# Four transformer layers on eight cores: loads held behind the first weights, window weights packed later, three key stacks read by ScalarE

## The chip, the cores and the metric

The kernel runs on the 8 cores of one Trainium2 chip. Every core runs the same program on its own 128 query tokens (two batch elements, four quarters of 512 tokens each), and no core talks to another. The time is the device time of the slowest core, in microseconds. The profile is one profiled execution, taken of all eight cores; its page shows core 4, the slowest.

## The reference

`reference()` chains four layers on x (2 x 512 x 128, 16 heads of 8). What is computed:

```python
x = L0(x)  # x += gate * self_attention(mod(ln(x)));  x += cross_attention(x, ctx) + ...;  x += gate * mlp_gelu(mod(ln(x)))
x = L1(x)  # shifted windows of 64; cross attention that keeps the 16 largest scores of 77; SwiGLU
x = L2(x)  # rotary self attention under a block mask; cross attention under a mask; gelu MLP
x = L3(x)  # x + cross_attention(ada_ln(x), ada_ln(ctx)) @ Wp + bp
```

In each attention the scores of a query are shifted by their maximum (the top-k one keeps 16 of them), exponentiated and summed with the values; `ada` is the product of the conditioning vector with a wide matrix and gives every shift, scale and gate.

## The kernel before

The work is cut into stages: SELF0, CROSS0 (layer 0), WINDOW, TOPK16 (layer 1), SELF2, CROSS2 (layer 2), CROSS3 (layer 3). In the first four the 512 tokens that a core needs as keys are split over four streams of 128 tokens, written (stage, stream); from SELF2's scores on only stream 0, the core's own tokens, goes on. Streams 1 to 3 give SELF2 just their keys and values.

A stage consists of named pieces, each of which fills one PSUM bank on TensorE and has it emptied by VectorE (DVE) or ScalarE (ACT): `hT` (transposed normed tokens), `q`, `k`, `v`, `mx` (one maximum in SELF0: TensorE L1596, DVE L1385), `m` and `mT` (the maxima as rows, placed among the queries by a small DMA, L821), `tk` (scores and their minimum or top values: TensorE L1608, L1618, L1633; DVE L1394; ScalarE's exponential L1113), `ex` (scores or probabilities transposed, then copied to SBUF: ScalarE L995 or L997, DVE L1271), `pv` (values summed), `save`, `oT`, `onT`, `proj`, `ha`, `hb`, `down`. Pieces outside the stages are `mod` 0 to 3 (the columns of ada's product, L1506), `gate` 0 and 1 (its rows, L1711, which GpSimd multiplies into the raw matrices, L954 and L956), `cn`, `cnx`, `cT`, `ck`, `cv` and `kb` (the context: variance, normed form, transposes, keys, values, keys spread by head) and `wcols`. At wcols, GpSimd makes two tables of bias rows (L925), scales a column (L930), waits for the last weight transfer and packs the window's query and key weights (L933); TensorE turns the bias rows to columns with four products (L1691), DVE copies them (L1363, L1364). What first uses them is WINDOW.

Which engine empties a piece is fixed by `reader` and, for `ex`, by the bit masks `EX_ON_V` (one mask of blocks per stage and stream). The order on each engine is a table written out: `TAKEN` has one string for each of TensorE, DVE, ScalarE and GpSimd, in which each letter takes the next piece of one of 18 queues that this engine has a part in (letters a to d: ordinary pieces of streams 0 to 3, e to h: maxima, i to l: `tk`, m to p: `ex` and sums, q: the list `ASIDE`, r: the stacks of SELF0). `BANK_DIGITS` gives each piece one of six banks, `FILL_DIGITS` the columns of filler products (L1487) ahead of it on TensorE, in steps of 128. `LOAD_LATER` tells after how many pieces ScalarE loads the next table of functions (L979). Engines obey these orders strictly: a piece that waits holds up all behind it on its engine.

At the start, SyncE issues the loads in one row (L803 to L815): half of X, columns, ada's first piece (128 KB), the first weights (`W[:, 0:W_FIRST]`, 192 KB: q0, k0, v0), the rest of ada (1664 KB), vrows, the context weights Wc, rows, the raw matrices Wg, a second piece of W, a mask, the rotary table, and the rest of W (1920 KB). It waits for nothing between them. The first chain of work is: norm of X, `mod` 0, transposes, hT on ScalarE (L1047), then q and k of SELF0 (L1563, which waits for the first weights), their split into three bf16 parts (L1014, L1281, L1019, L1288), the stacks (L1526, L1028, L1030) and `mx`. V is made at L1556 and gets its bias out of vrows on DVE (L1360).

Before SELF2's scores, each stream's keys are rotated, split into three bf16 parts on DVE (L1187, L1188, L1241, L1242, L1247, L1248) and stacked in two halves (`kstack` 0 and 1, TensorE L1534). ScalarE copies half 0 (L1034), DVE half 1 (L1294); the queries' halves are copied at L1040 (ScalarE) and L1299 (DVE). The first scores wait for all of them (`stacks_placed`).

Of the kernel before, what the change touches and what calls it, by code (L numbers as in the profile page):

```python
# [292 lines left out]
ASIDE = [("v", BOTH), ("mod", 1), ("mod", 2), ("mod", 3), ("wcols",), ("cn",), ("cnx",), ("cT",), ("ck",), ("kb", 0), ("cv",), ("kb", 1), ("kb", 2), ("kb", 3)] \  # L293
    + [("gate", i) for i in range(NGB)]
# [98 lines left out]
def banks_of(pieces, digits):  # L393

    last, out = {}, {}
    for x, digit in zip(pieces, "".join(digits)):
# [15 lines left out]
    ("eeggggeeqqeeggqgggeeeqqqgeegegqfqeeeeeqeqqffhhggggggfffffafhhaahhhhfffihiihifchmmccffffhhfhahkkh"
     "khhkoaoaoocbccbbdaajjddjjccanniiiinnlllmmlpbappaabbdkkddkkoiociddcicciblllibkkdlkjjkdjbjddnankoo"
     "aablbbclccljjljlajjcadaccaddcbaaabbaaccdcabdcdabdbcbddddbbbbadbiiiiimiimimiiiimmiiimmimmaaaaaaii"
     "iimaaaaaaaaaaiiiimmaa"),
    ("rrrrrrrrrregrrrrmmqmmmmooooemmmmmmmmmmoogmooaoofooooaaooihoiiicmmnnnnppmcnnppcfnnakkknnhppknnnnp"
     "nnppnppopppcppabpcabcbdjajaajjdiidiilnllmlcpabcpcadkkabkkdidobicdiddmmciclllmkpmbkbblkpjpjmdjjka"
     "dndoobolacabblljppccjljnpnpjpndnnabdcdbbdcbaadbiiiiimiimiiiiiiimmmmmiimmaiiiimmmmmaaaaaiiiimmmma"),
# [2 lines left out]
BANK_DIGITS = [
    "012345012345012530412530412531042104253014235042315031520452310425310425310243510245310425301425",
    "134012340123540213504215340241503203401325143052145320154320541325014352420143203124150241350410",
    "235410321504231542015342402414021543103210543542315023410251304230531053425143215405143054301205",
    "435235210523430545153043204310542354213541234051051024320342150431250431205412304150234152351435",
    "1405124031524031253420153425041250312504312504312504312504312504312504312",
]
FILL_DIGITS = [
    "000000010000000000000000000000000010110000000000000430000000000000000000000000000000000000000000",
    "000000010000000000001000000200000030010000000000000000000000000000000300000000000000000000000000",  # L430
    "0000002020002200043000010031202010002010004200000000000014000220080000c0410150450500081260030402",
# [1503 lines left out]
```

## Time and profile before

| | us |
|---|---|
| median of 3 runs | 271.67 (271.32 to 272.0) |
| profiled execution | 272.64 |
| span of its slowest core (core 4) | 270.9 |
| spans of its other cores | 266.7 to 270.5 |
| busy, core 4: TensorE, DVE, ScalarE, GpSimd | 245.9, 210.5, 192.5, 92.6 |

A span is the time from a core's first to its last instruction. TensorE's busy time contains 45.8 us of filler products, which keep its clock up. "PEclk" is the share of full clock that was granted. All cores follow one order, so that the same instruction can be looked up on each of them and the times compared.

### The profile page before, as it was taken

To read this page: it belongs to the slowest core of one execution; us is meant where nothing else is said; L and a number is where in the kernel's file an instruction comes from. 1 tells how busy PE (TensorE), PEld (TensorE's weight loads), DVE (VectorE), ACT (ScalarE), POOL (GpSimd) and SP (SyncE) were. 2 spreads that over 40 slices of the span, in tenths; PEclk is the share of its full clock that TensorE was granted. 3 is DMA by queue.
4 is the path that set the end of the run, shared out by engine and by line. 5 is a ranking of instruction groups with operands and counts; after the bars stand their busy time and mean duration, and the time that the engine had idled before them with its cause. 6 is when DMAs were issued, how large, how long until landed. Compare 5 with 4: busy or idle time off the path is not lost.

```text
span 270.9 us, 7941 instructions; the slowest of 8 cores (266.7 to 270.9 us)
## 1 busy us (share of the span) xinstructions
PE 245.9 (91%) x2873; PEld 165.9 (61%) x2894; DVE 210.5 (78%) x858; ACT 192.5 (71%) x542; POOL 92.6 (34%) x152
## 2 busy tenths in 40 slices
PE   6799979999999999999999999889999797889884
PEld 2346547666657777767655676457889575535542
DVE  5699966999985249779999999999799895353361
ACT  5562447878999889979999868998454486317342
POOL 4500027520304466043876476668421000000200
PEclk9999989999999999999999999999999999999999
DMA  6789800000000000000000000000000000000000
GB/s 137 227 264 314 293 3 2 3 4 3 5 3 5 2 0 2 2 4 4 0 2 2 2 2 1 2 2 1 2 4 0 2 0 2 2 0 1 4 0 10
DMA packets 2927, 8.97 MB, mean 33 GB/s; under 512 B 763, under 2 KB 1864, under 8 KB 2504
## 3 DMA queue, kind: packets, MB, share of 16 engines
q1 hardware_dynamic: 2384, 8.28, 9.9%
q8 instruction: 23, 0.38, 0.6%
q10 hardware_dynamic: 504, 0.18, 0.3%
q14 instruction: 16, 0.13, 0.2%
HBM read 8.34 MB, written 0.07 MB: 31 GB/s over the span
## 4 chain that ended last, share of the span: by engine, by line
PE 47%; DVE 25%; issue 13%; ACT 8%; POOL 6%; DVEq 0%; POOLq 0%; ACTq 0%
PE bank L1471 13%; PE outputs L1788 5%; DVE left L1414 4%; DVE left L1197 4%; PE bank L1727 3%; DVE top L1409 3%; DVE top L1417 3%; PE bank L1686 3%; PE bank L1487 2%; PE outputs L1807 2%; ACT PQ L1113 2%; PE bank L1633 2%; PE bank L1596 2%; PE bank L1673 2%; DVE mmax L1385 2%
## 5 line engine op out<-in xcount | busy, mean ns | idle before, releaser
L878 POOL TENSOR_TENSOR rstd<-veps,half_neg 128x1 f32<-128x1 f32 x27 | 15.2, 564 | 110.4 <-DVE veps L1183 110.4
L1487 PE MATMUL bank<-spread_out 128*128 128x512 bf16 (+3 forms) x181 | 45.8, 317 | 1.5 <-ACT PQ_others L1113 0.6
L1385 DVE TENSOR_REDUCE mmax<-bank 128x1 f32<-128x512 f32 x64 | 40.1, 682 | 1.8 <-PE bank L1596 1.7
L1113 ACT ACTIVATE PQ<-bank,shift 128x77 f32<-128x77 f32 (+2 forms) x80 | 25.4, 425 | 15.0 <-DVE shift L1394 14.6
L1113 ACT ACTIVATE PQ_others<-bank,shift 128x77 f32<-128x77 f32 (+1 forms) x144 | 34.0, 350 | 1.9 <-DVE left L1414 1.1
L1394 DVE TENSOR_REDUCE shift<-bank 128x4 f32<-128x308 f32 (+2 forms) x56 | 26.7, 517 | 5.2 <-PE bank L1633 3.0
L1487 PEld LDWEIGHTS bank<-spread_out 128*128 128x128 bf16 x196 | 18.9, 102 | 18.0 <-issue 8.1
L1271 DVE COPY PT<-bank 77x512 f32<-77x512 f32 (+1 forms) x33 | 22.0, 683 | 5.4 <-PE bank L1471 2.9
L995 ACT ACTIVATE PT<-bank 128x512 f32<-128x512 f32 x42 | 22.7, 609 | 4.1 <-PE bank L1727 3.9
L997 ACT ACTIVATE PT<-bank 77x512 f32<-77x512 f32 (+1 forms) x31 | 17.9, 599 | 5.1 <-PE bank L1471 5.0
L894 POOL TENSOR_SCALAR left<-left 128x308 f32<-128x308 f32 x16 | 15.7, 983 | 14.6 <-DVE left L1197 13.9
L1471 PE MATMUL bank<-ident,PQ 128*77 128x128 f32 (+1 forms) x136 | 19.5, 278 | 0.4 <-issue 0.2
L1471 PE MATMUL bank<-ident,PQ_others 128*77 128x128 f32 (+1 forms) x120 | 17.9, 278 | 1.7 <-POOL PQ_others L895 1.2
L1471 PEld LDWEIGHTS bank<-ident,PQ 128*77 128x77 f32 (+1 forms) x136 | 15.3, 144 | 4.7 <-issue 1.7
L1471 PE MATMUL bank<-ident,xhat 128*128 128x128 f32 x50 | 13.9, 299 | 3.5 <-DVE xhat L1224 1.6
L1633 PE MATMUL bank<-KCB,QC 32*128 32x308 f32 x80 | 16.1, 464 | 1.0 <-ACT QC L1078 0.8
L1431 DVE TENSOR_TENSOR X<-bank,X 128x128 f32<-128x128 f32 x28 | 8.1, 288 | 11.3 <-PE bank L1666 7.0
L979 ACT ACT_TABLE_LOAD x13 | 16.7, 1283 | 0.2
L883 POOL TENSOR_SCALAR xhat<-X,mv,rstd 128x128 f32<-128x128 f32 x20 | 16.1, 804 | 2.1
L1422 DVE RECIPROCAL rsum<-bank 128x16 f32<-128x16 f32 x19 | 4.8, 254 | 15.0 <-PE bank L1471 14.9
L1471 PEld LDWEIGHTS bank<-ident,PQ_others 128*77 128x77 f32 (+1 forms) x120 | 13.7, 146 | 4.4 <-POOL PQ_others L895 2.0
L1010 ACT COPY OG<-outputs 128x512 f32<-128x512 f32 (+1 forms) x22 | 11.9, 540 | 4.9 <-PE outputs L1794 2.4
(195 smaller groups left out, 587.5 us busy)
## 6 DMA issues: line engine op xcount, KB each, us to landing
W<-in_w SPq DMA_DIRECT2D x1, 1920.0 KB, 26.4
ada_then_heads<-in_ada SPq DMA_DIRECT2D x1, 1664.0 KB, 12.8
Wg<-in_raw SPq DMA_DIRECT2D x1, 1088.0 KB, 21.6
rows<-in_row SPq DMA_DIRECT2D x1, 896.0 KB, 19.4
context_then_hidden<-in_wc SPq DMA_DIRECT2D x1, 512.0 KB, 17.2
rope<-in_rope SPq DMA_DIRECT2D x1, 512.0 KB, 22.5
vrows<-in_vrow SPq DMA_DIRECT2D x1, 448.0 KB, 15.4
W<-in_w SPq DMA_DIRECT2D x1, 384.0 KB, 22.0
```

Of the source, the lines that this page charges most:

```text
L883: ins = pool.tensor_scalar(xhat[:, b, t, :], X[:, b * TH + t, :], mv[:, b, t, 0:1], rstd[:, b, t:t + 1], ALU.subtract, ALU.mult)
L894: link(pool.tensor_scalar(taken, taken, NEG, None, ALU.is_le))
L979: act.activation(unread[:, loads[0]:loads[0] + 1], col("cond"), function)
L995: act.activation(to, frm, ACT.Exp, scale=SCALE).then_inc(ready_by_scalar.sem, 1)
L997: act.activation(to, frm, ACT.Copy).then_inc(ready_by_scalar.sem, 1)
L1113: ins = act.activation(unturned(b, n)[:, k], src[:, k], ACT.Exp, bias=shift[:, b, n % kept, i:i + 1], scale=1.0 if s == TOPK16 else -1.0)
L1271: dve.tensor_copy(turned(x)[0:keys], bank(x)[0:keys, :])\
L1385: dve.tensor_reduce(mmax[:, b, t, h:h + 1], src[:, :], AX, ALU.max).then_inc(empty, 1)
L1394: found = dve.tensor_reduce(least, frm, AX, ALU.min)
L1471: return pe.matmul(to, frm, eye[0:n, 0:n], start=True, stop=True, is_transpose=True)
L1487: pe.matmul(to[:, 0:n], operands[:, 0:P], operands[:, 0:n], start=True, stop=True)
L1633: ins = pe.matmul(blocks, QC[r, b, 0:P], KCB[r, c, :, :], start=not masked, stop=True, skip_group_check=masked)
```

## The change

It does five things. SyncE waits for the first weights before it issues the rest of ada and everything behind it. `wcols` moves to the end of `ASIDE`: on GpSimd it now comes right after `gate` 1 (before: ahead of `cn`), on TensorE and DVE after the projections of CROSS0's streams 0 and 2 (before: after `mod` 3). The second halves of the key stacks of streams 1 to 3 in SELF2 are copied by ScalarE, so it copies both halves of three key stacks. Six `ex` copies go from DVE to ScalarE (one in WINDOW, one in TOPK16, four of SELF2's nine; CROSS3 keeps two on DVE, but another two blocks). And the order, bank, filler and table-load tables are new: 10 changes of ScalarE's table instead of 12, 72,704 filler columns instead of 72,320 outside the first ones. No arithmetic is changed.

```diff
-ASIDE = [("v", BOTH), ("mod", 1), ("mod", 2), ("mod", 3), ("wcols",), ("cn",), ("cnx",), ("cT",), ("ck",), ("kb", 0), ("cv",), ("kb", 1), ("kb", 2), ("kb", 3)] \
-    + [("gate", i) for i in range(NGB)]
+ASIDE = [("v", BOTH), ("mod", 1), ("mod", 2), ("mod", 3), ("cn",), ("cnx",), ("cT",), ("ck",), ("kb", 0), ("cv",), ("kb", 1), ("kb", 2), ("kb", 3)] \
+    + [("gate", i) for i in range(NGB)] + [("wcols",)]
...
-EX_ON_V = [[0, 0, 0, 0], [3, 15, 15, 13], [10, 14, 10, 0], [0, 0, 3, 0], [25529], [1], [5]]
+EX_ON_V = [[0, 0, 0, 0], [3, 15, 15, 13], [10, 12, 10, 0], [0, 0, 1, 0], [18506], [1], [3]]
...
     if x[0] in ("kstack", "qstack"):
-        return "V" if x[1][0] == SELF2 and x[2] else "S"
+        return "V" if x[1] == (SELF2, 0) and x[2] else "S"
...
-    ("reeggrrrggeeqqreeggrqeeggrrqrqrgeggeerreefgrrqeemmqeemmmmmqooooqqemmffmhhomgmmmggmmggmmmmmmooffm"
+    ("reeggrrrggeeqqreeggrqeeggrrrqregggrreeerrqfeemmqgemmmmmeeqooooqqemgfmhhmmoggmmmggmmmffmmmmmffffm"
...
-LOAD_LATER = [2, 2, 0, 0, 2, 1, 3, 0, 1, 0, 5, 0] * 99
+LOAD_LATER = [2, 1, 0, 0, 0, 0, 2, 0, 5, 0] * 99
...
             sp.dma_start(W[:, 0:W_FIRST], w_in[:, 0:W_FIRST]).then_inc(s_w0, 16)
+            sp.wait_ge(s_w0, 16)
             sp.dma_start(ada[:, ADA_SHIFT:], ada_in[:, ADA_SHIFT:]).then_inc(s_ada, 16)
```

## Rows read from the trace of the kernel before

**Rows 1.** Spans and clocks by core: span from first to last instruction, mean granted clock.
```profile
core 0: 267.3 us, clock 0.999
...
core 4: 270.9 us, clock 0.993
...
core 7: 266.7 us, clock 0.998
```

**Rows 2.** Timeline (start, length, engine, line, what): first L1608, cores 7 and 4.
```profile
209.51 0.38 PE L1608 MATMUL bank<-KS,QS 128*128 128x512 bf16 x1
...
213.69 0.38 PE L1608 MATMUL bank<-KS,QS 128*128 128x512 bf16 x1 [1.19 <-DVE KS L1294]
```

**Rows 3.** Timeline, L1563 on cores 7, 0, 4 and 3, in this order.
```profile
9.13 2.01 PE L1563 MATMUL bank<-hT,W 128*128 128x256 f32 x6 [0.22 <-ACT hT L1047]
...
9.80 2.01 PE L1563 MATMUL bank<-hT,W 128*128 128x256 f32 x6 [0.22 <-ACT hT L1047]
...
10.15 1.96 PE L1563 MATMUL bank<-hT,W 128*128 128x256 f32 x6 [1.16 <-DMA W<-in_w]
...
11.43 3.63 PE L1563 MATMUL bank<-hT,W 128*128 128x256 f32 x6 [2.40 <-DMA W<-in_w]
```

**Rows 4.** DMA issues (KB, us to landing): three of core 7, two of 3, one of 6.
```profile
ada_then_heads<-in_ada SPq DMA_DIRECT2D x1, 1664.0 KB, 10.5
vrows<-in_vrow SPq DMA_DIRECT2D x1, 448.0 KB, 11.1
...
W<-in_w SPq DMA_DIRECT2D x1, 192.0 KB, 4.4
...
ada_then_heads<-in_ada SPq DMA_DIRECT2D x1, 1664.0 KB, 13.7
...
W<-in_w SPq DMA_DIRECT2D x1, 192.0 KB, 9.1
...
vrows<-in_vrow SPq DMA_DIRECT2D x1, 448.0 KB, 16.7
```

**Rows 5.** Timeline, core 7: first mod 1 product and V's bias.
```profile
19.51 1.40 PE L1506 MATMUL bank<-acts,ada_then_heads 128*128 128x1 f32 x12
...
20.77 0.68 DVE L1360 TENSOR_TENSOR V<-bank,vrows 128x512 f32<-128x512 f32 x1
```

**Rows 6.** Core 4, timeline at the packing and context; then clock (.62) by stretch.
```profile
34.98 0.53 POOL L933 COPY W<-W 128x128 f32<-128x128 f32 x2 [23.39 <-DMA W<-in_w]
...
36.99 0.29 PE L1471 MATMUL bank<-ident,ctx 77*128 77x77 f32 x1 [1.71 <-DVE left L1234]
...
38.00:40.00 2.00, 1.99 (x16) 1.60 (x12) 1.83 (x4) 1.27 (x3) 0.00 (x0) 0.62 0.01 4
```

**Rows 7.** Core 4 by stretch: length; PE, PEld, DVE, ACT, POOL; clock, DMA, GB/s.
```profile
12.00:16.00 4.00, 2.78 (x12) 0.92 (x11) 3.50 (x6) 2.99 (x5) 0.00 (x0) 1.00 0.38 148
```

**Rows 8.** Timeline, core 6: hT on ScalarE.
```profile
9.88 1.02 ACT L1047 ACTIVATE hT<-bank,M 128x256 f32<-128x256 f32 x2 [1.67 <-PE bank L1471]
```

**Rows 9.** Timeline, core 4, GpSimd after the gates.
```profile
94.31 0.57 POOL L878 TENSOR_TENSOR rstd<-veps,half_neg 128x1 f32<-128x1 f32 x1 [3.41 <-DVE veps L1183]
```

**Rows 10.** Core 4 before SELF2's scores: timeline of DVE, and the stretch.
```profile
210.76 1.41 DVE L1299 TENSOR_SCALAR QS<-bank,odd_rows 128x512 bf16<-128x512 f32 x2
212.09 1.28 DVE L1294 CAST KS<-bank 128x512 bf16<-128x512 f32 x2
...
200.00:210.00 10.00, 9.87 (x129) 9.50 (x129) 9.24 (x37) 5.40 (x13) 1.11 (x2) 1.00 0.01 2
```

**Rows 11.** Groups by form, ScalarE: SELF2's exponentials and 128-row copies (busy, mean ns).
```profile
L1113 ACT ACTIVATE PQ<-bank,shift 128x512 f32<-128x512 f32 x16 | 10.2, 689 | 4.1 <-DVE shift L1394 4.0
...
L997 ACT ACTIVATE PT<-bank 128x512 f32<-128x512 f32 x9 | 5.2, 596 | 1.3 <-PE bank L1471 1.3
```

**Rows 12.** Core 4: a table load and what follows it; the stretch 170 to 180.
```profile
126.54 1.28 ACT L979 ACT_TABLE_LOAD   x1
127.83 0.20 ACT L979 ACTIVATE unread<-cols 128x1 f32<-128x1 f32 x1
...
170.00:180.00 10.00, 9.10 (x57) 5.84 (x58) 10.00 (x85) 9.39 (x32) 6.14 (x8) 1.00 0.01 2
```

More of the change, by code:

```diff
@@ L412 @@
[L412 to L418, printed above, removed]
@@ L419 @@
-    ("qqqqqqqbcaaacdcaqcbbcaaddccaaabbddiddicciibbkkkddkaabblccljljljjacdbbddbaaaaa"),
+    ("reeggrrrggeeqqreeggrqeeggrrrqregggrreeerrqfeemmqgemmmmmeeqooooqqemgfmhhmmoggmmmggmmmffmmmmmffffm"
+     "gmoooaoohhoaooaofoohhooohhoaffoaofiiiioohfmcmhhcmmcnnnnffmmffppncnnhnphhpcafnnhkkakkhhnpppnnpnho"
+     "ooannnppnnpnnnpponnpppoopppcpppcbacqbppbacdcdbabdjjjjcananaadiidnniinnmllllmcmmbpappapbcappbcdkk"
+     "adadkkbiiodbocdoodciibcdcddmmcllclklkmpmmbdkkbbbmjjpppdjjdndaoonnadnodabllloboobclcacbbpjjcaacjc"
+     "jnppnpppnadcdndnnabacaabdabadccdcbbbdaabccdadddbabbbddbbiiiiimimmmiiiimmmmiimiimimmmmmimmmmmaaaa"
+     "aiiiimmmmmmmmaaaaaaaaaaaiiiimmmmmmmmaaa"),
@@ new lines @@
+    ("ggeeggeqqeeggeqggeegeqqggqeeeqfeeegeeqeqqgfhhggggffgffffafhhaahhhhfffihiifimcmhhccfffffhhhahkkhk"
+     "hhkoooaaocbccbbdqaajdjjjcdnnaciinniimllmllbapppaabbdkkddkkioociddcicbcillilbkkdlkjjkdjbjddankoaa"
+     "blbbclccljjljljajcadaccaddcbaaabbaaccdcabdcdbdbbddddbbbbaaiiiiimimiiiimiiiiimimaaaaaaiiiimaaaaaa"
+     "aaaaiiiimmaa"),
+    ("rrrrrrrrrerrrgrrmmqmmmmooooemmmmmmmmmmgmooooaoofooooaaooihoiiicmmnnnnmppcnnpcpfnnakkknnpphknnpnn"
+     "nnppnppopppcppabpcadbcbjajaajdjdiiiinllmllcapbcpcadkakbkkdidobicdiddmmciclllmkpbmkbblkpjpjmdjjnk"
+     "adndooobolcbablpcljacjljpnnppjpndnnacbddbbacdcbaddbbiiiimmiiiiimmimiimiimmmmiimmmaiiiimmmmmaaaaa"
+     "iiiimmmma"),
@@ L420 @@
+    ("qqqqqqacdbaaccaaqqcbbaacdcdabbcddidicdcaiibkkkddbkaabblclcjljljjacdbbddbaaaaa"),
 ]
 BANK_DIGITS = [
[L422 to L425, printed above, removed]
@@ L426 @@
-    "1405124031524031253420153425041250312504312504312504312504312504312504312",
+    "012345012345034510234512304520314031542035123054120354132504321503425103421504352130543201352401",
+    "305214305231042531402513042351042043250415302145310425130425103542013451520130152031450231502304",
+    "152301435024150413204153202340234012501324510312342501243052143014053201402540251431435014350231",
+    "451041503502425040302534513401325425402424021413043250525021354023154023150421354205134205340234",
@@ L427 @@
+    "0254025410325410241305241052304135241350241350241350241350241350241350241",
 ]
 FILL_DIGITS = [
[L429 to L432 removed]
@@ L433 @@
-    "050300000000000000000000000000000000002d9qa702080102e9y60000t350092500220",
+    "000000010000000000000000000000000000000000000000100000200000000000000000000000000000000000200000",
+    "000000010100000000010002000000000810020100000000000000000000010000000000000000000000000000000000",
+    "00000200000003000026000110000510020200020002500000000020040000206000020022021302144424d1004a0500",
+    "31002030280093012012001000000000105a2e82334218c669a95639000000007000002020000002d000000002000210",
@@ L434 @@
+    "53020020000000000000000000000000000000394z46000l02029ax20000na70067340434",
 ]
-LOAD_LATER = [2, 2, 0, 0, 2, 1, 3, 0, 1, 0, 5, 0] * 99
+LOAD_LATER = [2, 1, 0, 0, 0, 0, 2, 0, 5, 0] * 99
 PE_ORDER, DVE_ORDER, ACT_ORDER, POOL_ORDER = [order_of(engine, turns) for engine, turns in zip("TVSP", TAKEN)]
```

5 lines of the change are left out of this document (removed).

## The prediction, made before the changed kernel was run

> **What bounds the kernel now.** The time is that of the slowest core, so the first view is spans and clocks by core [rows 1]: 266.7 to 270.9 us for eight cores that run one program, with the lowest granted clock (0.993) on the slowest. The profiled execution took 272.64 us, 1.74 above its slowest span and 0.97 above the median of the runs, 271.67. I work on that execution and add 1.74 at the end.
>
> Where do the cores part? As a mark take the first product of SELF2's scores (L1608): 209.51 us on core 7, 213.69 on core 4 [rows 2]. From there to the end both take 57.2. So the whole spread is older than that mark, and two waits for weights out of HBM make it.
>
> First wait: L1563, the first key product, starts at 9.13, 9.80, 10.15 and 11.43 us on cores 7, 0, 4 and 3 [rows 3]. On 7 and 0 it waits for ScalarE (hT), on 4 and 3 for the first weights, whose 192 KB took 4.4 us on core 7 and 9.1 on core 3 [rows 4]. Core 3 also runs these products slower, 3.63 us for 2.01, so that it is 3.9 behind core 7 after them; it ends 3.8 behind.
>
> Second wait: GpSimd stands 23.39 us at L933, where it packs the window's weights, for the last and largest weight transfer [rows 6]. The context's rstd is queued behind it, DVE's ctx_hat needs the rstd, and TensorE's transpose of ctx_hat starts only at 36.99, after an idle 1.71. The granted clock of core 4 is 0.62 in 38 to 40 us, partly at its 1.2 GHz level, just after TensorE had idled. Core 4 against core 7: 1.02 later at L1563, 4.18 later at L1608; 3.2 us came from this wait and the low clock after it. On core 7, whose weights land at about 31, nothing waits.
>
> **The first transfers.** SyncE now waits for the first weights before it issues nine other loads: the rest of ada, vrows, Wc, rows, Wg, two pieces of W, the mask and rope; behind them come only the maxima's small copies, from 30 us on. What it buys: the first weights share the engines with nothing but X, the small columns and ada's first piece. I take core 7's 4.4 us [rows 4] for their landing, 2.2 + 4.4 = 6.6; the bounds are an instant landing and no gain at all. At 6.6 no core waits for them any more, and hT alone sets L1563: core 0's 9.80, core 7's 9.13, and on core 6 a hT that starts at 9.88 [rows 8] because ada's first piece came late there, which loses its rivals as well. So the slowest core starts like core 0.
>
> The Trainium skill (DMA: Bandwidth & Descriptors, Queues, rings and completion order) says that one issuing engine has one ring on each DMA engine, consumed in ring order. By it the big ada transfer, issued behind the first weights on the same queue, can't delay them, and a hold buys nothing on its own core. That is the third rival below. The trace leaves it open: 4.4 to 9.1 us for the same bytes.
>
> **The context off the weights' wait.** wcols goes behind the gates on GpSimd, and behind stage CROSS0's projections on TensorE and DVE. cn then waits only for DVE's variance, ready at 31 us on core 4, and its two rstd take 1.1 together, so ctx_hat is possible from 32.3, before DVE's turn for it. With both causes of spread gone and the old tables, the slowest core would show core 0's span, 267.3 [rows 1]: a gain of **3.6**. Bounds: 266.7 (core 7), and 268.1 for core 6's start (9.88 + 0.6 = 10.48 for L1563, 1.35 after core 7's; 266.7 + 1.35).
> What wcols costs in its new place: 0.1 + 0.78 + 0.24 + 0.53 = 1.65 us of GpSimd, where it has 3.41 idle before the rstd at 94.31 [rows 9]; an output bias of 0.45 goes there too. 2.1 fits in 3.4, so nothing; without that cover it would be 1.65. Four one-column products on TensorE (0.5 us) move from one busy stretch to another.
>
> **The delayed loads.** They are issued 3.9 us later (6.6 for 2.67). First to be used are ada's rest by mod 1 (L1506, at 19.51 on core 7) and vrows by V (L1360, at 20.77) [rows 5]. On core 7 they landed at 2.7 + 10.5 = 13.2 and 3.1 + 11.1 = 14.2 [rows 4]: with 3.9 more, 17.1 and 18.1, in time. On core 6 vrows took 16.7, so 19.9, and 23.8 after the change, where a core that starts like core 0 wants it at 20.77 + 0.67 = 21.4: 2.4 late. But not all of the 3.9 comes through, as core 4's DMA engines were only 0.38 busy in 12 to 16 us [rows 7]. Bounds 0 and +2.4; I take **+0.3**. Everything later has room: the gates are at 39 us and more, the packing is past 90.
>
> **Key stacks and copies.** Before SELF2's first product DVE is busy 9.24 of 10 us, and its chain ends with the query halves (1.41) and two key stacks (1.28) [rows 10]. One more key stack of SELF2 stands ahead of each of the two last splits. Three of the four go to ScalarE, busy 5.40 of 10. DVE's copies start 0.60 apart, so DVE has 1.8 less. But the last stacks then end on ScalarE, which can start them only when TensorE has made them, at about the same time as now. Bounds -0.6 and -1.8; **-1.4**, near the upper one since DVE has next to no idle time there.
>
> Inside SELF2 four of nine copies of transposed scores go from DVE to ScalarE. DVE loses 2.4 us of work. ScalarE then has 16 exponentials of 0.689 and 11 copies of 0.596 [rows 11], together 17.6 us of a stage of 20.6 (213.69 to 234.3): close to being the bound itself. Bounds -1.0 and +1.0; **-0.5**.
>
> **The middle, 60 to 200 us.** One copy in WINDOW and one in TOPK16 leave DVE, where it is full (10.00 of 10 in 170 to 180 [rows 12]): 1.2 less. Two of 12 table changes vanish, 1.28 + 0.20 each, 3.0 of ScalarE, which mostly has slack. The rest is a new order with nearly the same filler (72,704 columns for 72,320). A new order can lose as well: bounds -2.5 and +1.5; **-0.6**, half of DVE's share.
> The Trainium skill (ScalarE: Activation LUTs, What ACT_TABLE_LOAD costs) adds a drain of about 1.38 us to each load, which would make 5.3 us of the two. The trace disagrees: in [rows 12] the next instruction starts 1.29 us after the load does.
>
> **Sum.** 270.9 - 3.6 + 0.3 - 1.4 - 0.5 - 0.6 = 265.1, and 1.74 around it: **266.8 us**.
>
> **Rivals.**
> First, only the start pays and the tables give nothing: 267.3 + 0.3 + 1.74 = 269.3. For it: ScalarE near its limit in SELF2, and a middle in which all engines are near full.
> Second, the held loads come too late on a slow core: DVE stands 2.4 us before V, TensorE idles behind it, and the low clock takes 1.5 more, half of what the second wait cost core 4: 267.3 + 3.9 - 2.5 + 1.74 = 270.4. Against it: core 6's 16.7 us were measured with nine transfers and the first weights all under way.
> Third, and slower: the hold does not speed the first weights. Core 3's land at 11.3 again, its span stays 270.5, and the loads now start at 11.3. With core 3's 13.7 us [rows 4] ada lands at 25.0. Core 3 wants it for mod 1 at 19.51 + 3.9 = 23.4: 1.6 late, and 1.5 for the clock. 270.5 + 1.6 + 1.5 + 1.74 = 275.3, less 2.5 of the tables: **272.8**. It decides once the first weights land after about 10.5 us on any core. What speaks for it as a mechanism: the weights are queued ahead of everything that the hold keeps back. Against it: their landing differs by 4.7 us between cores, which their own 192 KB can't explain, but company on the engines and in HBM can; and the hold thins the company of all eight cores at once. (For this rival speaks the ring order of the Trainium skill, above.)
> Fourth, the tables give more: the middle its whole bound. 265.1 - 1.9 - 0.5 + 1.74 = 264.4.
>
> **Chances.** Forecast 0.62, first rival 0.16, second 0.07, third 0.07, fourth 0.08. Faster by over 0.3% (about what a measurement of this kernel can tell from no change) is forecast, first and fourth: 0.86. The second lies near that border and counts as same, 0.07; slower 0.07. The range 264.0 to 270.0 holds the forecast with the bounds of its terms, the first and the fourth.
>
> **What the profile will show.** Right: L1563 waits for hT and never for a transfer, on any core, and starts at 9.8 or earlier; the spans lie within 1.5 us of each other; no clock below 1.00 in 30 to 60 us; GpSimd's wait for the last weights is gone, and ctx_hat comes before 34. L1360 waits some tenths at most for vrows. The slowest core's first L1608 is at 208 to 209 (209.51 + 0.67 + 0.3 - 2.0), and 56.7 follow it. Wrong: first weights that land after 9 us on any core, a wait of L1360 or L1506 for a transfer of over 1 us, ScalarE busy over 9 of 10 in SELF2 with DVE or TensorE waiting for it, or spans that still differ by 4 us.

## The result: 0.5% faster, a quarter of the forecast

The changed kernel took 270.96 us (median), the kernel before 272.12 in the same series: ratio 0.9952, 95% interval 0.9930 to 0.9975, so 1.3 us faster (1.2 by the medians). Forecast were 266.8, range 264.0 to 270.0. The direction was right; the time lies outside the range. Ratios compare fast executions alone: one that shows a die at a lower clock, or that takes over 1.5% more than the fastest of its kernel, is left out.

The profiled execution took 272.23 us. Spans and clocks by core, to be held against [rows 1]:

```profile
core 0: 265.6 us, clock 0.994
core 1: 269.0 us, clock 0.985
core 2: 265.1 us, clock 0.994
core 3: 270.4 us, clock 0.981
core 4: 265.5 us, clock 0.994
core 5: 268.5 us, clock 0.986
core 6: 267.4 us, clock 0.987
core 7: 265.6 us, clock 0.992
```

The quickest cores gained, the last ones hardly, and the spread is 5.3 us, where the prediction wanted 1.5. Again the slowest cores have the lowest clocks, and again the spread is older than SELF2. Timeline of cores 0 and 3 at the first L1610 (L1608 before, [rows 2]):

```profile
209.95 0.38 PE L1610 MATMUL bank<-KS,QS 128*128 128x512 bf16 x1 [0.83 <-DVE QS L1301]
...
214.69 0.38 PE L1610 MATMUL bank<-KS,QS 128*128 128x512 bf16 x1
```

55.7 us follow on both, where 57.2 did before. So the end of the program did better than forecast, and what is missing was lost earlier.

**The start did what was said of it.** Timeline of core 1: the first key product, the context's statistics and ctx_hat, and V's bias on core 3 (last line), for [rows 3, 5, 6]:

```profile
8.84 1.58 PE L1565 MATMUL bank<-hT,W 128*128 128x256 f32 x5 [0.22 <-ACT hT L1049]
...
29.32 0.21 DVE L1185 TENSOR_SCALAR ctx_veps<-ctx_mv 77x1 f32<-77x1 f32 x2
29.45 1.27 DVE L1387 TENSOR_REDUCE mmax<-bank 128x1 f32<-128x512 f32 x2
30.64 0.59 DVE L1236 TENSOR_SCALAR left<-ctx,ctx_mv,ctx_rstd 77x128 f32<-77x128 f32 x2
...
20.02 0.68 DVE L1362 TENSOR_TENSOR V<-bank,vrows 128x512 f32<-128x512 f32 x1
```

L1565 starts at 8.63 to 9.73 us on the eight cores, waiting for hT on all; ctx_hat comes at 30.4 to 31.5; nobody waits for ada or vrows.

**The new wait comes right behind that.** Timeline of core 1, SyncE's last weight transfer and its maxima rows (SPq), then TensorE:

```profile
12.45 0.60 SPq L817 DMA_DIRECT2D W<-in_w  x1
29.03 3.05 SPq L823 DMA_DIRECT2D QS<-mT  x2
...
32.69 0.60 PE L1598 MATMUL bank<-KS,QS 64*128 64x512 bf16 x3
36.61 0.61 PE L1729 MATMUL bank<-QS,KS 64*128 64x128 bf16 x8 [3.31 <-DMA QS<-mT]
```

L1729 is the first score of SELF0. It needs the row of maxima that SyncE copies from mT into QS, 6 KB, issued at 29.03. Its landing is to be read beside that of the last weights. DMA issues of core 1:

```profile
W<-in_w SPq DMA_DIRECT2D x1, 1920.0 KB, 23.9
...
W<-in_w SPq DMA_DIRECT2D x1, 192.0 KB, 4.7
```

12.45 + 23.9 = 36.35, and the score starts at 36.61. The first weights do land in 3.9 to 4.7 us on all cores now, for 4.4 to 9.1 in [rows 4]; but the last ones, issued 0.4 to 5.3 us later than on the same cores before, land at 33.0 to 36.3 instead of 31.0 to 35.3. TensorE idles for the copy on five cores by over 1 us (1.17 to 3.31) and on core 4 by 0.59. On five of these six the score starts 0.1 to 0.3 us after W's landing; on core 7 it starts at 34.48 and W lands only at 35.8. So the copy is late while W is under way, but need not come last.

**Then the clock.** Core 1 by stretch (length; PE, PEld, DVE, ACT, POOL; clock, DMA share, GB/s):

```profile
30.00:35.00 5.00, 3.30 (x19) 1.25 (x17) 5.00 (x12) 2.57 (x5) 0.70 (x2) 1.00 0.96 387
35.00:40.00 5.00, 3.39 (x25) 2.63 (x27) 0.35 (x2) 1.91 (x6) 0.00 (x0) 0.57 0.03 9
40.00:45.00 5.00, 5.00 (x65) 3.49 (x62) 3.85 (x12) 3.43 (x8) 3.30 (x5) 0.75 0.01 3
45.00:50.00 5.00, 5.00 (x99) 3.36 (x97) 4.52 (x9) 3.10 (x7) 4.11 (x8) 1.00 0.01 1
```

In full microseconds of the same core the clock is 0.50, the 1.2 GHz level, from 36 to 42 us. The same stretches of core 2, which did not wait, have 1.00. The spread has the same origin as before [rows 6], a late W, in a new place: there it held GpSimd, here it holds a 6 KB copy.

### The profile page after: what moved, and what is told of

It is laid out like the page before. It is cut to its first block, busy times and chain, and to the rows that moved or that the text cites. A ratio compares the mean times of both kernels' runs of the same rounds, so it can differ in the third digit from the quotient of the medians.

```text
span 270.4 us, 7967 instructions; the slowest of 8 cores (265.1 to 270.4 us)
## 1 busy us (share of the span) xinstructions
PE 251.1 (93%) x2896; PEld 167.9 (62%) x2896; DVE 205.4 (76%) x849; ACT 196.0 (73%) x547; POOL 92.2 (34%) x152
## 4 chain that ended last, share of the span: by engine, by line
PE 63%; DVE 19%; ACT 9%; issue 3%; DMA 2%; POOL 2%; DVEq 0%; ACTq 0%; POOLq 0%
PE bank L1473 16%; PE bank L1489 7%; PE outputs L1790 5%; PE bank L1729 3%; PE bank L1635 3%; PE outputs L1809 3%; DVE mmax L1387 3%; DVE left L1416 3%; PE bank L1675 2%; PE bank L1598 2%; DMA QS<-mT 2%; PE bank L1528 2%; PE bank L1688 2%; DVE left L1199 2%; PE bank L1620 2%
## 5 line engine op out<-in xcount | busy, mean ns | idle before, releaser
L1489 PE MATMUL bank<-spread_out 128*128 128x512 bf16 (+3 forms) x198 | 50.8, 323 | 2.3 <-ACT PQ_others L1115 1.0
L1115 ACT ACTIVATE PQ<-bank,shift 128x77 f32<-128x77 f32 (+2 forms) x80 | 25.4, 410 | 12.8 <-DVE shift L1396 11.6
L999 ACT ACTIVATE PT<-bank 77x512 f32<-77x512 f32 (+1 forms) x37 | 21.5, 602 | 5.0 <-PE bank L1473 5.0
L1273 DVE COPY PT<-bank 77x512 f32<-77x512 f32 (+1 forms) x27 | 18.0, 682 | 7.9 <-PE bank L1473 7.9
L1473 PE MATMUL bank<-ident,PQ 128*77 128x128 f32 (+1 forms) x136 | 21.0, 288 | 0.2
L1473 PEld LDWEIGHTS bank<-ident,PQ 128*77 128x77 f32 (+1 forms) x136 | 15.9, 149 | 5.4 <-ACT PQ L1115 2.2
L1729 PE MATMUL bank<-QS,KS 64*128 64x128 bf16 x256 | 13.9, 224 | 2.9 <-DMA QS<-mT 2.5
L1433 DVE TENSOR_TENSOR X<-bank,X 128x128 f32<-128x128 f32 x28 | 8.0, 288 | 11.2 <-PE bank L1668 6.9
L1473 PEld LDWEIGHTS bank<-ident,PQ_others 128*77 128x77 f32 (+1 forms) x120 | 13.9, 149 | 4.0 <-ACT PQ_others L1115 1.1
L1060 ACT ACTIVATE hT<-bank,M 128x128 f32<-128x128 f32 x20 | 9.3, 471 | 7.4 <-PE bank L1473 7.4
```

Source lines behind the costliest of these rows:

```text
L999: act.activation(to, frm, ACT.Copy).then_inc(ready_by_scalar.sem, 1)
L1115: ins = act.activation(unturned(b, n)[:, k], src[:, k], ACT.Exp, bias=shift[:, b, n % kept, i:i + 1], scale=1.0 if s == TOPK16 else -1.0)
L1273: dve.tensor_copy(turned(x)[0:keys], bank(x)[0:keys, :])\
L1473: return pe.matmul(to, frm, eye[0:n, 0:n], start=True, stop=True, is_transpose=True)
L1489: pe.matmul(to[:, 0:n], operands[:, 0:P], operands[:, 0:n], start=True, stop=True)
L1729: return pe.matmul(to[:, i * SH:(i + 1) * SH], KS[r, pair, kt * P:(kt + 1) * P], QS[r, pair, b * SH:(b + 1) * SH], start=True, stop=True)
```

## The experiments

All ratios are to the kernel before; "quickest" and "slowest" are medians, over the executions compared, of the shortest and longest span of the eight cores. For the kernel before these are 266.8 and 270.1, for the changed one 263.2 and 269.0. These two columns say more than the time: the tables move the first, the transfers the second. A ratio is not the quotient of two medians (e1's medians give 0.988, e3's 0.983). A difference in us that is worked out from ratios has that of the medians beside it where the two part.

```
                                       ratio   95% interval      quickest slowest
e1  changed, no hold                   0.9824  0.9771 to 0.9878   263.1   266.6
e2  changed, 2 maxima rows on ScalarE  0.9874  0.9819 to 0.9928   263.4   267.1
e3  changed, W late                    0.9788  0.9743 to 0.9832   262.9   265.2
e4  changed, more filler               0.9918  0.9879 to 0.9957   263.1   267.9
e5  before, hold                       1.0096  1.0062 to 1.0129   267.2   273.3
e6  before, packing moved              0.9987  0.9949 to 1.0026   266.7   270.1
e7  before, packing moved, W late      0.9982  0.9944 to 1.0021   266.4   269.6
e8  changed, W late, no hold           0.9840  0.9784 to 0.9896   263.1   266.1
e9  e3 and more filler                 0.9795  0.9751 to 0.9840   263.0   264.0
e10 e3, key stacks back on VectorE     0.9848  0.9807 to 0.9889   263.8   266.1
e11 e3, nine copies back on VectorE    0.9900  0.9861 to 0.9939   265.0   267.2
e12 e7, bias columns late              1.0014  0.9985 to 1.0042   266.7   270.8
e13 e3, all 0.5 us later               0.9771  0.9724 to 0.9818   263.5   264.4
e14 e3, all 1.0 us later               0.9774  0.9727 to 0.9821   263.4   264.5
e15 e3 again                           0.9775  0.9727 to 0.9823   262.8   265.3
e16 e9 again                           0.9773  0.9714 to 0.9832   263.0   265.4
```

**e1, without the hold**

```diff
             sp.dma_start(W[:, 0:W_FIRST], w_in[:, 0:W_FIRST]).then_inc(s_w0, 16)
-            sp.wait_ge(s_w0, 16)
```

> The changed kernel without SyncE's wait for the first weights. Theory A (the hold pays, the small maxima copy behind the last W transfer is what costs): first weights land anywhere in 4.4 to 9.1 us again, on some cores the layer norm's hT no longer ends last before L1565 and the k product starts up to 1 us late; W lands 0.5 to 1 us sooner, so the wait of the first scores for the maxima row shrinks from 3.3 to 2.3 to 2.8 us on the worst core: ratio to the kernel before 0.993 to 1.000. Theory B (the hold is only a cost, since it puts W and the copy behind it later): the ratio falls to 0.990 or below.

0.9824: the ratio of theory B. Against the changed kernel's 0.9952 the hold costs 1.3%, 3.5 us (2.4 by the medians). Both its cost and what it buys show in the profile, an execution of 270.21 us that is the longest of the six and not among the five compared. Timeline of the first mod product, the first k product and the first score on core 5, then the k product on core 4:

```profile
9.54 0.71 PE L1507 MATMUL bank<-acts,ada_then_heads 128*128 128x1 f32 x4 [2.86 <-DMA ada_then_heads<-in_ada]
...
13.92 2.01 PE L1564 MATMUL bank<-hT,W 128*128 128x256 f32 x6 [0.17 <-ACT hT L1048]
...
38.21 0.44 PE L1728 MATMUL bank<-QS,KS 64*128 64x128 bf16 x8
...
8.92 1.58 PE L1564 MATMUL bank<-hT,W 128*128 128x256 f32 x5 [0.22 <-ACT hT L1048]
```

Four of eight cores start late, at 11.6 to 13.9 us, later than any in [rows 3]. The first weights take 4.6 to 8.8 us again, but these cores do not wait for them: ada's first piece lands at 7.3 to 9.4 us there, for 5.6 to 6.1 on the other four and 5.3 to 6.1 in the changed kernel. `mod` 0 waits for it, and hT comes late. So the hold also speeds a transfer that was issued ahead of the first weights. On the other side W, issued earlier, lands at 30.2 to 35.0 us, no core waits for the maxima row, and none falls below 1.00 in 30 to 50 us. On core 5 the late start moves the end by its own length (268.0 for core 4's 263.0); a late maxima row adds the clock.

**e2, two maxima rows on ScalarE's queue**

```diff
-SP_ORDER = [x for x in ACT_ORDER if x[0] == "mT"] + [("out", (CROSS3, 0))]
+MAXIMA = [x for x in ACT_ORDER if x[0] == "mT"]
+SP_ORDER = MAXIMA[2:] + [("out", (CROSS3, 0))]
...
                     act.copy(mT[:, b, half, :], src[0:3 * H2, :].bitcast(BF16)[:, 0:SH]).then_inc(empty, 1)
+                    if x in MAXIMA[:2]:
+                        act.wait_ge(emptied_by_scalar.sem, emptied_by_scalar[x])
+                        act.dma_start(four(QS, half, slice(b * SH, (b + 1) * SH), MAXIMA_ROWS), mT[:, b, half, :])\
+                          .then_inc(s_ms[b][half], 16)
```

> The changed kernel with its first two maxima rows copied by ScalarE's queue instead of SyncE's. Theory A (the copy waits its turn in SyncE's ring behind the 1920 KB of W): it lands within 2.5 us of its issue on every core, the first scores of L1729 (L1734 or so here) start at 33.8 to 34.6 us on all cores, the clock stays at 1.00 from 35 to 45 us, the slowest span falls from 270.4 to 266.5 to 268, ratio 0.980 to 0.988. Theory B (the copy is slow because the DMA engines are busy with W whatever the ring): it lands when W lands, waits of 1 to 3 us stay, ratio 0.993 to 0.998.

The ratio is theory A's, the profile is not. Timeline of core 7, ScalarE's issue, SyncE's last weights and the first score:

```profile
29.57 0.88 ACTq L1098 DMA_DIRECT2D QS<-mT  x1
...
12.00 0.67 SPq L818 DMA_DIRECT2D W<-in_w  x1
...
36.54 0.40 PE L1734 MATMUL bank<-QS,KS 64*128 64x128 bf16 x8 [2.25 <-DMA QS<-mT]
```

Those weights took 24.3 us, so they landed at 36.3, and a copy of 6 KB from another queue, issued at 29.57, came in with them. On four cores the score comes 1.4 to 2.4 us late in this way, 0.2 to 0.3 after W's landing. So SyncE's queue is not what holds the copy back; being under way together with W is. The Trainium skill (DMA: Bandwidth & Descriptors, Queues, rings and completion order) says that the increment which reports a transfer is written only after every earlier write of the same DMA engine, across its queues. This core's 36.3 and 36.54 agree with it. But the trace shows more than a late report. DMA queues of core 7 in two windows, 29.57 to 34.00 and 34.00 to 36.50 us (packets, MB, share of the engines; q1 is SyncE's queue, q10 ScalarE's):

```profile
q1 hardware_dynamic: 113, 1.52, 95.6%
...
q10 hardware_dynamic: 60, 0.01, 2.4%
```

In the first window ScalarE's queue moves no packet at all; all of its two rows run after 34.00. With nothing large under way (e3, core 1) the same row has landed 2.0 us after its issue, 29.32 to 31.33.

The move has a cost of its own: with ScalarE issuing, cores without a wait need 24.8 us from k product to first score, for 24.3. Why the ratio is better than 0.9952 all the same is not settled: on the other four cores of this profile the row came in time.

**e3, the last weights behind the second maxima row**

```diff
-            sp.dma_start(W[:, W_SECOND:], w_in[:, W_SECOND:]).then_inc(s_w, 16)
...
                       .then_inc(s_ms[b][half], 16)
+                if x == SP_ORDER[1]:
+                    sp.dma_start(W[:, W_SECOND:], w_in[:, W_SECOND:]).then_inc(s_w, 16)
```

> The changed kernel with the last W transfer (1920 KB, first read past 90 us) issued by SyncE behind its second maxima row. Both theories A and B of the copy say that its wait goes (nothing large is under way at 29 us): first scores at 33.8 to 34.6 us on all cores, ratio 0.980 to 0.988; W itself lands by 45 us, before the third maxima row at 41 us by A may wait some us for it at 41 to 45 us. Theory C (the spread of the cores and the slow clock at 35 to 45 us have another cause than this copy): late first scores and ratio stay, 0.993 to 0.998.

0.9788, 1.6% below the changed kernel with one line moved, a little past what was expected. Core 1 again, timeline and stretches (the page's columns as above), then the slowest and the quickest span:

```profile
32.42 0.52 SPq L825 DMA_DIRECT2D W<-in_w  x1
...
33.43 0.44 PE L1730 MATMUL bank<-QS,KS 64*128 64x128 bf16 x8
...
35.00:40.00 5.00, 4.99 (x75) 3.93 (x75) 4.90 (x14) 4.53 (x12) 3.30 (x5) 1.00 0.98 321
40.00:45.00 5.00, 4.94 (x107) 3.21 (x108) 4.78 (x9) 2.80 (x6) 4.31 (x9) 1.00 0.10 35
...
core 2: 265.5 us, clock 0.994
...
core 7: 262.7 us, clock 1.000
```

The first scores start at 32.9 to 34.0 on all cores without a wait, and W alone on the engines lands in 7.6 to 11.2 us instead of 22 to 25. This prices the new wait on core 1: the score 3.18 us earlier (36.61 - 33.43), and from there to SELF2's first mask product 174.1 us instead of 176.6, so 2.4 for the clock: 5.6 together, and the spans differ by 269.0 - 263.4 = 5.6. (The wait alone is 3.5, as core 1 also starts its k product 0.29 later in e3.)

**e5, e6, e7 and e8: the parts one by one.** e5 is e1's line added to the kernel before, e8 is e3 without that line. e6 moves GpSimd's packing only:

```diff
                 if x[0] == "wcols":
...
-                    pool.wait_ge(s_w, 16)
-                    for i, name in enumerate(("q1", "k1")):
...
                     if x[1] == NGB - 1:
                         pool.wait_ge(weighted.sem, len(GATED))
                         pool.memset(VWIN[:, :, :], 1.0).then_inc(s_window, 1)
+                        pool.wait_ge(s_w, 16)
+                        for i, name in enumerate(("q1", "k1")):
...
```

(the loop that packs W1 goes along unchanged), and e7 is e6 with e3's edit.

> The kernel before with SyncE's wait for the first weights and nothing else. Theory A (the hold brings every core's L1563 product to 8.6 to 9.8 us but W lands some 1.5 us later, and here two chains end at W: GpSimd's packing ahead of the context layer norm, and the maxima rows): context and first scores later by 1 to 2 us on the cores where W was late, ratio 0.998 to 1.008. Theory B (the hold helps by itself, as the earliest layers gain up to 3.5 us on the slowest core): ratio 0.985 to 0.993.

1.0096: theory A with a larger price, 2.6 us slower (3.2 by the medians). Core 7 starts its k product at 8.81 and ends at 274.0. Timeline, GpSimd and TensorE:

```profile
35.76 0.52 POOL L934 COPY W<-W 128x128 f32<-128x128 f32 x2 [24.19 <-DMA W<-in_w]
...
37.77 0.39 PE L1472 MATMUL bank<-ident,ctx 77*128 77x77 f32 x1 [3.77 <-DVE left L1235]
```

[rows 6] had 34.98 and an idle 1.71 there. The granted clock of this core is 0.63 in 35 to 40 us and 0.50 in 40 to 45.

> The kernel before with GpSimd's two packing copies of W1 moved behind gate 1 (the bias rows and all order tables stay), no hold. Theory A (the packing move carries the gain: no engine waits for W ahead of 90 us, and without the hold the maxima row seldom waits either; only the cores whose first weights land late stay late): ratio 0.982 to 0.990, the slowest cores those whose L1563 starts past 10 us. Theory T (the order tables carry the gain of the changed kernel without hold, 0.982): ratio 0.993 to 1.000.

0.9987, not to be told from no change: theory T. The cores whose W is late do gain (from k product to first score all eight take 25.9 us; cores 1 to 4 and 6 of the kernel before took 26.6 to 27.9). But the slowest core gains nothing: without the hold the latest k product of a profile starts at 10.6 to 13.9 us (e1, e6, e7, e8, e12; 11.8 in this one), and it sets the time.

> The kernel before with the packing behind gate 1 and the last W transfer issued behind the second maxima row, no hold and the old tables. With fewer bytes in flight the first weights may land earlier too. Theory A (order tables give 1 to 1.5 us of the 5.7 us that the changed kernel gains with W late): ratio 0.982 to 0.988. Theory T (the tables give nothing): 0.977 to 0.981. Theory U (the tables give 3 us or more): above 0.990.

0.9982: the old tables keep their time even with nothing in the way; beside e8's 0.9840 the tables are worth 1.4%, 3.9 us (3.3 by the medians). Theory U. "Tables" here means all that is left of the change: the orders, banks and fillers, the moved copies and the place of the bias columns.

> The changed kernel with W late and without the hold. Theory A (each core's span is 263 us plus what its first k product starts past 8.9 us, and plus 1.5 to 2 us where the clock dips at 136 to 142 us; without the hold some cores start 2 to 5 us late, as with W early): slowest core 266 to 268, ratio 0.982 to 0.988, so the hold is worth 1 to 2 us once W is out of the way. Theory B (the late starts came from W's 1920 KB itself; W late cures them and the hold is a pure cost of up to 0.5 us): starts at 8.6 to 9.8 on all cores, ratio 0.976 to 0.979.

0.9840, theory A: some cores wait for the first weights again, up to 1.92 us. Beside e1's 0.9824 W's place makes no difference that shows when there is no hold. With W late the hold is worth 0.5% (0.9788 against 0.9840; the two intervals overlap, and they ran on different chips), for a cost of 1.3% with W in its old place.

**e10 and e11: the two sets of moved copies, put back.** e10 takes the second-half key stacks of streams 1 to 3 out of ACT_ORDER and puts them into DVE_ORDER, at the places that they had:

```diff
+OURS = [("kstack", (SELF2, b), 1) for b in (2, 3, 1)]
+ACT_ORDER = [x for x in ACT_ORDER if x not in OURS]
+for x, behind in zip(OURS, [("ln", (SELF2, 1), 0), ("qstack", (SELF2, 0), 1), OURS[1]]):
+    DVE_ORDER.insert(DVE_ORDER.index(behind) + 1, x)
...
```

> The changed kernel with W late and the second-half key stacks of streams 1 to 3 copied by VectorE again, as in the kernel before. Theory P (the prediction's term: 0.7 us for each of the two VectorE copies that end the stage): the first mask product of the self-attention (L1608 in the kernel before) comes 0.6 to 1.4 us later against the first score, ratio 0.981 to 0.984. Theory N (the stage is set by ScalarE's copies and the stream chain in front of them, which end together with VectorE's): within 0.2 us, ratio 0.978 to 0.980.

Timelines of the first mask product: e3 core 1 with its VectorE and ScalarE, then e10 core 1 with its VectorE.

```profile
205.11 0.69 DVE L1297 CAST KS<-bank 128x512 bf16<-128x512 f32 x1
205.72 1.40 DVE L1302 TENSOR_SCALAR QS<-bank,odd_rows 128x512 bf16<-128x512 f32 x2
206.21 1.26 ACT L1037 CAST KS<-bank 128x512 bf16<-128x512 f32 x2 [0.47 <-PE bank L1537]
207.56 0.38 PE L1609 MATMUL bank<-mask_q,identb 128*128 128x512 bf16 x1 [0.61 <-DVE QS L1302]
```

```profile
205.59 1.40 DVE L1313 TENSOR_SCALAR QS<-bank,odd_rows 128x512 bf16<-128x512 f32 x2
206.90 1.28 DVE L1308 CAST KS<-bank 128x512 bf16<-128x512 f32 x2
208.24 0.39 PE L1620 MATMUL bank<-mask_q,identb 128*128 128x512 bf16 x1 [1.42 <-DVE KS L1308]
```

In e3 ScalarE's last two key stacks end at 207.47, 0.09 before the mask product, and VectorE's query copy, which the row names, at 207.12 already; so it is ScalarE that ends the stage. From the first score to here 174.1 us in e3 and 208.24 - 33.22 = 175.0 in e10: the copies are worth 0.9 us in the new order, theory P (the ratio, 0.9848, lies a little above its range). Yet the old order takes no longer than the new one over this stage (e7's core 4: 209.28 - 35.09 = 174.2). So the rest of the new order costs what the copies give.

e11 sets EX_ON_V of SELF2 back to 25529 and gives VectorE and ScalarE the turns of the kernel before for that stage (t and e are the pieces tk and ex of SELF2 by number; `merged` puts them in place of the old ones):

```diff
+EX_ON_V[SELF2] = [25529]
+DVE_ORDER = merged(DVE_ORDER, "t0 t1 t2 t3 t4 e0 t5 t6 e3 t7 t8 t9 e4 t10 t11 e5 e7 t12 t13 t14 e8 e9 t15 e13 e14")
+ACT_ORDER = merged(ACT_ORDER, "t0 t1 t2 t3 t4 e1 e2 t5 t6 t7 t8 t9 t10 t11 e6 t12 t13")
...
```

> The changed kernel with W late and nine instead of five of the sixteen probability copies of the third self-attention on VectorE, in the order of the kernel before. Theory P (the prediction's 0.5 us): from the first mask product to the end 0.3 to 0.8 us longer, ratio 0.980 to 0.982. Theory Q (all of the 1.45 us that this stage gained are these copies): 1.2 to 1.8 us longer, ratio 0.983 to 0.986. Theory R (they are worth nothing, the new TensorE order is): within 0.2 us.

Stretches of e3's core 1 and of e11's core 3:

```profile
210.00:228.00 18.00, 17.25 (x220) 12.78 (x219) 11.32 (x20) 15.06 (x28) 0.00 (x0) 1.00 0.01 3
```

```profile
210.00:228.00 18.00, 16.09 (x197) 11.18 (x199) 13.81 (x22) 12.75 (x23) 0.00 (x0) 1.00 0.01 2
```

With the copies on ScalarE VectorE falls from 13.81 to 11.32 us of 18, ScalarE rises to 15.06, and TensorE, the bound, from 16.09 to 17.25. From the mask product to the end e11 takes 57.7 us and e3 55.8: 1.9 us, above theory Q's bound, and more than the 1.6 that the stage gained on the old order (e7's core 4: 266.7 - 209.28 = 57.4).

**e12, the bias columns late** (e7, and in both lists the columns moved behind the first layer)

```diff
+for order, behind in ((PE_ORDER, ("oT", (SELF0, 3), 0)), (DVE_ORDER, ("oT", (SELF0, 3), 0))):
+    order.remove(("wcols",))
+    order.insert(order.index(behind) + 1, ("wcols",))
...
```

> The kernel before with packing behind gate 1 and W late (ratio 0.998 before), and the bias columns of the window weights (TensorE 0.50 us, VectorE 0.30 us, in the kernel before at 28 to 29.5 us) moved behind the first layer's last output on both engines, as the new tables do. Old tables need 25.95 us from the first k product to the first score, new ones 24.3. Theory C (half of that difference is these columns): 25.1 to 25.6 us, ratio 0.995 to 0.997. Theory D (the difference is the order of the maxima and the filler in front of the first score): 25.8 to 26.0, ratio 0.997 to 1.000.

From k product to first score 25.8 us on seven cores, for 25.95 with the columns early and 24.3 with the new tables; ratio 1.0014. Theory D: the columns are 0.15 us of it, and what remains is the order of maxima and filler. Which piece of that order, no run tells.

**e4, e9, e13 to e16: a clock that falls without a wait.** On five of eight cores of the changed kernel's profile the clock drops near 140 us, two of them cores that had dropped at 36 already. Stretches of core 0, then of core 3, the slowest:

```profile
136.00:138.00 2.00, 2.00 (x11) 1.09 (x10) 2.00 (x17) 1.11 (x6) 1.83 (x3) 0.81 0.03 8
138.00:140.00 2.00, 2.00 (x11) 1.79 (x10) 2.00 (x19) 1.40 (x6) 0.80 (x1) 0.50 0.02 4
140.00:142.00 2.00, 2.00 (x30) 1.20 (x28) 0.99 (x8) 1.21 (x5) 1.50 (x2) 0.84 0.00 0
...
142.00:144.00 2.00, 2.00 (x10) 1.84 (x10) 2.00 (x17) 0.84 (x3) 1.38 (x3) 0.52 0.01 4
144.00:146.00 2.00, 2.00 (x24) 1.33 (x21) 1.60 (x13) 1.32 (x5) 0.99 (x1) 0.62 0.00 0
```

TensorE is busy in every one of these, and the profile of the kernel before has 1.00 there. It costs 1.5 us: on the one fallen core of e3's profile first score to mask product is 209.65 - 34.00 = 175.65, on the others 174.0 to 174.1. So the slowest core of the changed kernel pays twice: from first score to mask product it takes 178.5 us, core 1 with the first drop alone 176.6. e4 and e9 put back 2304 columns of filler just ahead, to the changed kernel and to e3:

```diff
+FILL.update({("q", (3, 0)): 1024, ("hT", (1, 3), 1): 1536})
```

> The changed kernel with the filler of the kernel before put back at two pieces in 128 to 140 us (q of the fourth layer 256 to 1024 columns, hT of stream 3 none to 1536: 2304 columns, 0.96 us at 2.4 GHz). Theory F (the missing filler lets the clock fall to 0.50 to 0.84 in 136 to 142 us on core 0 and takes back the 1.3 us that the stages up to 131 us had gained): clock 1.00 there, L1610's first at 208.5 instead of 209.95 on core 0, ratio 0.988 to 0.992. Theory G (the fall comes from elsewhere, or filler on the path costs what the clock gives): ratio 0.995 to 1.000, L1610's first at 209.9 or later.

> The changed kernel with W late (ratio 0.979 before) and the two fillers of the kernel before at 128 to 140 us (2304 columns). Theory F (filler there keeps the clock; the new tables, with less of it, let it fall to 0.72 in 136 to 142 us on some cores, 1.5 to 2 us each): 1.00 on all eight cores, all spans 263.0 to 264.3, ratio 0.974 to 0.978. Theory G (the fall is not a matter of this filler): some core falls again, ratio 0.979 to 0.983.

The times settle little: 0.9918 for e4, whose profile still has late maxima rows on four cores, and 0.9795 for e9. But in both profiles core 5 falls with the filler in place, to 0.50 in 138 to 140 us and 0.72 in 136 to 142. Side by side on one chip:

> The changed kernel with W late, again, beside the next one. Theory F (the filler of e16 prevents the fall): at least one core with 0.994 and a span of 265.0 to 265.6 in four of five executions, median 267.0 to 267.4, 1.0 or more above e16. Theory G (it does not): the same median as e16 within 0.5.

> The changed kernel with W late and the two fillers, again. Theory F: slowest core at 263.6 to 264.2 in four of five executions, median 265.6 to 266.0. Theory G: a core at 265.3 in more than half of them, median 266.8 to 267.4.

Medians 267.18 and 267.33 us, two fallen cores in e16's profile and none in e15's: theory G, this filler does not prevent the fall. There was another trail: in the profiles of the new tables, e15's and e16's included, no core with its first score before 33.85 us had fallen (0 of 53), and of those with it at 33.86 to 34.10 13 of 14 had. So e13 and e14 shift e3's program by one copy (e14: two) that nothing reads:

```diff
                     act.wait_ge(emptied_by_vector.sem, emptied_by_vector[("mod", 0)])
+                    for i in range(1):
+                        act.copy(unused[:, i, :], src[:, 0:2 * SH])
...
```

> The changed kernel with W late, and one copy of 128x256 (0.5 us) that nothing reads on ScalarE ahead of the first hT, so that all that follows comes 0.5 us later: first scores at 33.4 to 34.5 us instead of 32.9 to 34.0. Theory M (the clock falls at 136 to 142 us on the cores that reach that stretch at one moment, which is when the first score stands at 33.86 to 34.10 us): two to five of eight cores fall, those with their first score there; spans of the others 263.5, of these 265.5. Theory C (chance, wherever the core stands): about one of eight, and not tied to the first score.

> The same with two such copies, 1.0 us: first scores at 33.9 to 35.0 us. Theory M: those at 33.86 to 34.10 fall; of those past 34.2 few do, as of the ten such cores in earlier profiles (two of ten). Theory C: about one of eight anywhere.

Of the nine cores with a first score at 33.80 to 34.14 only two fell, and none of the other seven. Core 2 of e3 (first score 34.00) and core 2 of e14 (34.05), same stretch:

```profile
138.00:140.00 2.00, 2.00 (x11) 1.77 (x11) 2.00 (x20) 1.53 (x6) 0.72 (x1) 0.50 0.02 4
```

```profile
138.00:140.00 2.00, 2.00 (x34) 1.49 (x32) 2.00 (x20) 1.97 (x8) 0.94 (x2) 1.00 0.01 4
```

Theory M falls as it was put: the moment of the first score goes with the fall in the earlier profiles, and not in these two. What sets it stays open. Nor is it a matter of the new tables alone: core 2 of e6, with the old ones, falls at 145 to 149 us. One of its stretches:

```profile
146.00:148.00 2.00, 2.00 (x66) 1.62 (x64) 1.98 (x17) 1.50 (x6) 0.31 (x2) 0.50 0.03 8
```

The two shifted kernels are not slower than e15 beside them (medians 266.4 and 266.5 us for 267.2, which the intervals don't part).

**The best version.** e3: 0.9788 and 0.9775 in two series. By the ratios it is 5.8 to 6.1 us faster than the kernel before and 4.5 to 4.8 faster than the changed one; by the medians 4.7 to 5.3 and 3.8. No variant of it can be told from it for the better.

## Why the prediction was wrong, point by point

**What bounds, and where the spread comes from:** right. The spread is made for the most part by late weights ahead of SELF2, and the changed kernel shows the same pair, an idle TensorE and then a low clock. Its slowest core loses 2 us more to the second fall of the clock.

**The first transfers:** right as far as they go. First weights 3.9 to 4.7 us on all cores, hT alone sets L1565, at 8.63 to 9.73. The third rival, that the hold does not speed them, is refuted: without it 4.6 to 8.8 (e1), and at most 5.5 in any other profile with it. Whether a core's own loads or those of the other seven slowed them no run separates, as every core holds; so the ring order of the Trainium skill (DMA: Bandwidth & Descriptors, Queues, rings and completion order), which speaks of a core's own queue, is neither confirmed nor refuted. What the prediction had as an aside about core 6, ada's first piece, is what makes the four late starts of e1.

**The step that failed** is the wait put at nothing in "Everything later has room", and with it the term of +0.3 for the delayed loads. "Behind them come only the maxima's small copies, from 30 us on" names what waits, and the sum has no term for it. The prediction costed ada at nothing and vrows at 0.3, neither of which was waited for, and passed over the last and largest of the nine loads, since after the packing move no engine reads it before 90 us. It still occupies the DMA engines until 33 to 36 us, and the maxima row issued at 29 to 30 lands about with it. In place of +0.3 the runs show +4.5 us (the changed kernel against e3, where only this transfer is moved; 3.8 by the medians). The whole hold, with what it gives at the start, costs 3.5 (against e1; 2.4 by the medians).

**"With both causes of spread gone", a gain of 3.6:** wrong for the same reason. The second cause was not removed but handed on. In the kernel before the maxima row was in time: with 25.95 us from k product to first score, cores 1 and 4 want it at 35.1 and 36.1, and W landed at 34.2 and 34.9 there. The hold moves W to as late as 36.3, and the new tables want the row 24.3 us after the k product, on core 1 at 33.1. Both count: with the old 25.95 it would be wanted at 34.8, an estimate by which about half of the wait would be left. No run has the hold and the packing move with the old tables. The packing move alone gives 0.1%, which is not to be told from nothing (e6), the hold alone costs 1.0% (e5).

**Key stacks, -1.4:** the size was wrong for the change as a whole. The copies themselves give 0.9 us (e10), inside the bounds, but first score to mask product is 174.0 to 174.1 us for 174.2 with the old tables. The prediction named what ends the stage instead, "the last stacks then end on ScalarE" (207.47 in e3, with the product at 207.56), but took only a small part off for it.

**Inside SELF2, -0.5:** right in direction, too small, outside its bound of -1.0. It measured -1.6 (57.4 to 55.8) and e11 puts 1.9 on the copies. ScalarE was counted as nearly the bound, at 17.6 us of 20.6; but it is TensorE that profits, and ScalarE is 15.06 of 18 without holding it up.

**The middle, -0.6:** with the key stacks -2.0 was forecast between first score and mask product, -0.2 came, and on the cores where the clock falls near 140 us it took 1.2 to 2.0 us more than on the others. The bound of +1.5 had allowed for a loss, but not by this.

**Not in the sum:** the tables shorten k product to first score from 25.95 to 24.3 us, -1.65. With it the tables are worth 3.4 to 3.6 us on an undisturbed core, where 2.5 was forecast.

**The rivals.** The second, at 270.4, came nearest, in kind too: a held load late on some cores, TensorE idle behind it, then a low clock. But it named vrows and V, and gave the clock 1.5 us and the whole case a chance of 0.07; it was W, by way of the maxima row, and the clock took 2.4 on core 1. The first (no gain from the tables) and third (first weights not faster) are refuted by e7 beside e8 and by e1. The fourth wanted the middle's whole bound, where next to nothing came.

**The chance of 0.86 for faster** rested on terms that were all counted as independent of the two waits. Faster by over 0.3% did come, but by another sum. With W late the time, 267.2 in e3, lies inside the range, and in part that is luck: between first score and mask product the slowest core of e3 is 3.4 us worse than forecast, as its clock falls there, while k product to first score (-1.65, not in the sum) and SELF2 (1.1 more than forecast) make up most of it.

## What to carry to other kernels

When transfers are held back or a wait for one is removed, follow every transfer to its landing, also those that nobody waits for any more, and list the small copies issued in between: here each came about as late as the large one, from either of two queues. Put a transfer that is read late behind the last small copy that is needed early. And read quickest and slowest core apart: here one part of the change moved the first by 3.6 us while another took most of it back on the second.

## What the runs showed of the hardware

A 6 KB copy issued at 29.57 us on ScalarE's queue landed with 1920 KB of SyncE's queue at 36.3, and its queue moved no packet before 34.0 (e2, core 7); with no large transfer under way such a copy took 2.0 us (e3, core 1). The 1920 KB took 21 to 27 us behind other loads and 7.3 to 11.3 alone. With the later loads of all cores held, the first weights took 3.9 to 4.7 us for 4.6 to 8.8, and ada's first piece landed at 5.3 to 6.1 us for 5.6 to 9.4 (changed kernel and e1). A TensorE idle of 2.5 to 3.3 us was followed by granted clocks of 0.55 to 0.77 in 35 to 45 us, 2.4 us on top of the wait on core 1 of the changed kernel; behind an idle of 1.17 (its core 7) it was 1.1 us, and behind one of 1.51 (e2, core 4) the clock stayed at 1.00. And the clock fell to its 1.2 GHz level for about 3.5 us near 140 us on some cores whose TensorE shows as busy throughout, and on others not; more filler ahead did not prevent it.
